# Earlier first transfers, a later place for the expert weights, and 110 warm-up products in a ViT tower kernel

### What is the reference?

```python
y = conv3x3_depthwise(x) + conv_b
h = mean_pool_8x8(y).reshape(b, 64, C)
h = concatenate([cls_tok, h], axis=1)
# mixer: three stages along the 64 (+1) tokens
p = einsum('btw,wvs->btvs', layer_norm(h), W_proj)
y = p[..., 0]
for i in range(3):
    y = irfft(rfft(y, axis=1) * F[..., i], n=n, axis=1) * p[..., i + 1]
h = h + y
# experts: all 8 are computed, two are kept
xn = layer_norm(layer_norm(h))
top_p, top_i = top_k(softmax(xn @ Wg), 2)
hid = gelu(einsum('bsd,edh->bseh', xn, W1) + b1)
o = einsum('bseh,ehd->bsed', hid, W2) + b2
h = h + layer_norm(xn1 + sum(o[top_i] * conf))     # xn1: the inner normalised h
```

### What does the change do?

ScalarE no longer waits for the constants before it issues its half of tile 0. SyncE issues tile 2 of x ahead of the expert weights instead of behind them. Rows 2 and 3 change places in the ring. There are 110 warm-up products instead of 90, and the scheduler's estimate of one falls from 240 to 200 ns; the estimates of some loads change too. `SUM_TILES` is empty, so the paths that it guards, an adding DMA among them, issue nothing.

```diff
-ROW_PLACE = {r: n for n, r in enumerate(KEPT_ROWS + (3, 2, 4, 5, 6))}
+ROW_PLACE = {r: n for n, r in enumerate(KEPT_ROWS + (2, 3, 4, 5, 6))}
 LOAD_ORDER = (1, 3, 2, 4, 5, 6, 0, 7)
+SUM_TILES = ()
...
-WARM = 90
+WARM = 110
...
-            put("DMA", 1750 if t or r != LOAD_ORDER[0] else 3500, 0, "load_x", t, r, after)
+            put("DMA", 1750 if t else 1600, 0, "load_x", t, r, after)
...
         if t == 0:
-            put("DMA", 3300, 0, "load_mixer")
-        if t == 1:
+            put("DMA", 3800, 0, "load_mixer")
+        if t == 2:
             for e in range(NE):
-                put("DMA", 1500, 0, "load_w", 0, e)
+                put("DMA", 1700, 0, "load_w", 0, e)
...
-        put("PE", 240, 1000, "warm", 0, n, [("cls_copy", 0, 0), ("cls_proj", 0, 0)])
+        put("PE", 200, 1000, "warm", 0, n, [("cls_copy", 0, 0), ("cls_proj", 0, 0)])
...
-            load_tile(1)
+            for t in (1, 2):
+                load_tile(t)
             for e in range(NE):
                 eng.dma_start(w1_stage[:, e, :], w1[:, e, :]).then_inc(w1_loaded[e], 16)
                 eng.dma_start(w2s[:, e, :, :], w2[:, e, :, :]).then_inc(w2_loaded[e], 16)
...
-            for t in range(2, TILES):
+            for t in range(3, TILES):
                 load_tile(t)
...
-            eng.wait_ge(S["consts_loaded"], CONSTS)
             for r in LOAD_ORDER:
                 load_half(eng, 0, r, 1, P // 2, BLOCKS // 2)
```

More of the change, by code:

```diff
@@ L54 @@
 KEPT_ROWS = (0, 1, 7)
-ROW_PLACE = {r: n for n, r in enumerate(KEPT_ROWS + (3, 2, 4, 5, 6))}
+ROW_PLACE = {r: n for n, r in enumerate(KEPT_ROWS + (2, 3, 4, 5, 6))}
 LOAD_ORDER = (1, 3, 2, 4, 5, 6, 0, 7)
+LOAD_SOME = (1, 2, 0, 7)
+SUMMED = ((1, 3), (2, 4), (1, 5), (2, 6))
+SUM_TILES = ()
 ROW_PLAN = ((1, 3), (2, 4), (1, 5), (2, 6), (1, 2))
 ROW_AFTER = {2: (0,), 3: (1,), 4: (2, 3)}
-ROW_ADDS = len(ROW_PLAN)
 COL_ADDS = 4
@@ L77, in plain, with loaded, row_adds, added @@
     return GROUP_TILES[g] == 1
+def loaded(t):
+    return LOAD_SOME if t in SUM_TILES else LOAD_ORDER
+def row_adds(t):
+    return range(len(SUMMED) if t in SUM_TILES else 0, len(ROW_PLAN))
+def added(t, n):
+    return sum(len(row_adds(u)) for u in range(t)) + row_adds(t).index(n) + 1
 def place(t, r):
-    return (POOL * t + ROW_PLACE[r]) % RING
+    return (sum(len(loaded(u)) for u in range(t)) + ROW_PLACE[r]) % RING
 def place_users(n):
-    return [(t, r) for t in range(TILES) for r in LOAD_ORDER if place(t, r) == n]
+    return [(t, r) for t in range(TILES) for r in loaded(t) if place(t, r) == n]
 def last_user(t, r):
@@ L100, in landings, with sums_landed, freed_by @@
     return sum(2 if plain(GROUP_OF[u]) else 1 for u, _ in users[:users.index((t, r)) + 1])
-def adds_until_free(t, r):
-    return ROW_ADDS * t + max(n for n, (_, src) in enumerate(ROW_PLAN) if src == r) + 1
+def sums_landed(t, n):
+    dst = SUMMED[n][0]
+    users = [u for u in SUM_TILES if u < t and any(place(u, r) == place(t, dst) for r, _ in SUMMED)]
+    return 2 * len(users) + n // 2 + 1
+def freed_by(t, r):
+    return max(n for n, (_, src) in enumerate(ROW_PLAN) if src == r)
 def columns(g):
@@ L148, in stage_graph @@
     for t in range(TILES):
-        for r in LOAD_ORDER:
+        for r in loaded(t):
             after, prev = [], last_user(t, r)
@@ L152, in stage_graph @@
                 u, q = prev
-                after = [("terms", u, TERM_OPS - 1)] if q in KEPT_ROWS else \
-                    [("rows", u, adds_until_free(u, q) - ROW_ADDS * u - 1)]
-            put("DMA", 1750 if t or r != LOAD_ORDER[0] else 3500, 0, "load_x", t, r, after)
+                after = [("terms", u, TERM_OPS - 1)] if q in KEPT_ROWS else [("rows", u, freed_by(u, q))]
+            put("DMA", 1750 if t else 1600, 0, "load_x", t, r, after)
+        for n, (dst, src) in enumerate(SUMMED if t in SUM_TILES else ()):
+            put(f"LAG{t}_{n}", 3000 if n < 2 else 9000, 0, f"landed{t}_{n}", t, n,
+                [("load_x", t, dst) if n < 2 else ("issue_sum", t, n - 2)])
+            put(f"SUM{t}_{n}", 9000, 0, f"load_sum{t}_{n}", t, n, [("issue_sum", t, n)])
         if t == 0:
-            put("DMA", 3300, 0, "load_mixer")
-        if t == 1:
+            put("DMA", 3800, 0, "load_mixer")
+        if t == 2:
             for e in range(NE):
-                put("DMA", 1500, 0, "load_w", 0, e)
+                put("DMA", 1700, 0, "load_w", 0, e)
     first = -20
@@ L186, in stage_graph @@
         for t in range(GROUP_START[g], last_t + 1):
-            for n, (dst, src) in enumerate(ROW_PLAN):
-                put("DVE", 1225, w, "rows", t, n,
-                    [("load_x", t, dst), ("load_x", t, src)] + [("rows", t, b) for b in ROW_AFTER.get(n, ())])
+            for n in range(len(SUMMED)) if t in SUM_TILES else ():
+                put("POOL", 950, w - 9, "issue_sum", t, n, [(f"landed{t}_{n}", t, n)])
+            for n in row_adds(t):
+                dst, src = ROW_PLAN[n]
+                after = [("load_x", t, dst), ("load_x", t, src)] + [("rows", t, b) for b in ROW_AFTER.get(n, ())] \
+                    if t not in SUM_TILES else [(f"load_sum{t}_{b}", t, b) for b in range(len(SUMMED))]
+                put("DVE", 1225, w, "rows", t, n, after)
             for n in range(COL_ADDS):
                 put("DVE", (1350, 960, 560, 560)[n], w, "cols", t, n,
-                    [("cols", t, n - 1)] if n else [("rows", t, ROW_ADDS - 1), ("load_x", t, 0), ("load_x", t, 7)])
+                    [("cols", t, n - 1)] if n else [("rows", t, len(ROW_PLAN) - 1), ("load_x", t, 0), ("load_x", t, 7)])
             for n in range(WHOLE_ADDS):
@@ L493, in build @@
         x_row = [sem(f"x_row{n}") for n in range(RING)]
+        x_sum = {}
         w1_loaded = [sem(f"w1_loaded{e}") for e in range(NE)]
@@ L539, in load_tile @@
                     elif prev:
-                        eng.wait_ge(S["rows_added"], adds_until_free(*prev))
+                        eng.wait_ge(S["rows_added"], added(prev[0], freed_by(*prev)))
                     if plain(g):
@@ L632, in _ @@
                         .then_inc(S["w1_lo_ready"], 1)
+                if stage == "issue_sum":
+                    dst, src = SUMMED[k]
+                    first = GROUP_START[GROUP_OF[g]] * IMG * NWIN
+                    half = g - GROUP_START[GROUP_OF[g]]
+                    if k < 2:
+                        eng.wait_ge(x_row[place(g, dst)], XROW * landings(g, dst))
+                    else:
+                        eng.wait_ge(x_sum[place(g, dst)], XROW * sums_landed(g, k - 2))
+                    eng.dma_start(xb[:, place(g, dst), :],
+                                  windows[first:first + BLOCKS, src, half * HALF:(half + 1) * HALF],
+                                  accum_op=ALU.add).then_inc(x_sum[place(g, dst)], XROW)
                 if stage == "std0":
@@ L1102, in add_rows @@
                 for before in ROW_AFTER.get(n, ()):
-                    eng.wait_ge(S["rows_added"], ROW_ADDS * t + before + 1)
-                if n not in ROW_AFTER:
+                    if before in row_adds(t):
+                        eng.wait_ge(S["rows_added"], added(t, before))
+                if t in SUM_TILES:
+                    for last in (2, 3):
+                        eng.wait_ge(x_sum[place(t, SUMMED[last][0])], XROW * sums_landed(t, last))
+                elif n not in ROW_AFTER:
                     landed(t, dst)
-                if src > 2:
+                if src > 2 and t not in SUM_TILES:
                     landed(t, src)
@@ L1113, in add_columns @@
                 if n == 0:
-                    eng.wait_ge(S["rows_added"], ROW_ADDS * (t + 1))
+                    eng.wait_ge(S["rows_added"], added(t, len(ROW_PLAN) - 1))
                     landed(t, 0)
```

### What does the profiler show before the change?

The page is one execution under the profiler, slowest core; times in us unless marked ns, Lnnn a source line. Parts: engine busy times, 40 slices in busy tenths (PEclk is TensorE's granted clock), DMA queues, the critical chain, the costliest instruction groups (busy, mean ns, idle before and its releaser), DMA issues.

```text
span 279.5 us, 4706 instructions; the slowest of 8 cores (270.7 to 279.5 us)
## 1 busy us (share of the span) xinstructions
PE 226.6 (81%) x1655; PEld 205.3 (73%) x1655; DVE 177.8 (64%) x482; ACT 110.0 (39%) x307; POOL 96.2 (34%) x122
## 2 busy tenths in 40 slices
PE   0599059968779999388999987998999799999960
PEld 0269059857669877277989976987998679988950
DVE  0406687479679988979997899999833433422000
ACT  0070010250177430035643337555324753676850
POOL 0009410296229970500322161633112431223533
PEclk9999755598999999869999997999998999999995
DMA  2999999999696591069395049300000010000000
GB/s 81 205 262 255 354 327 284 319 292 327 219 286 253 165 405 46 1 193 403 84 390 135 2 118 246 89 19 2 1 2 0 0 22 0 2 0 0 2 19 11
DMA packets 15783, 40.70 MB, mean 146 GB/s; under 512 B 3056, under 2 KB 5136, under 8 KB 15760
## 3 DMA queue, kind: packets, MB, share of 16 engines
q1 hardware_dynamic: 13904, 37.77, 43.5%
q10 hardware_dynamic: 1856, 2.63, 3.9%
HBM read 39.86 MB, written 0.53 MB: 145 GB/s over the span
## 4 chain that ended last, share of the span: by engine, by line
PE 53%; DVE 14%; ACT 8%; DMA 8%; issue 6%; POOL 6%; ACTq 2%; SPq 2%; POOLq 0%; DVEq 0%
PE bank L657 52%; DMA xb<-in_x 6%; ACT hid L859 4%; DVE xb L1127 3%; POOL acc L643 3%; DVE prod L1226 2%; POOL rstd L574 2%; SPq L549 2%; DVE prod L1218 2%; ACTq L524 2%; DMA ln_bc<-in_ln_b 1%; ACT scaled L859 1%; ACT xn_f L859 1%; DVE eq L1066 1%; ACTq L1004 1%
## 5 line engine op out<-in xcount | busy, mean ns | idle before, releaser
L859 ACT ACTIVATE hid<-bank,b1s 128x256 f32<-128x256 f32 (+2 forms) x160 | 57.0, 437 | 42.5 <-PE bank L657 42.0
L657 PE MATMUL bank<-w2s,hid 128*128 128x128 f32 x512 | 65.2, 276 | 1.4 <-ACT scaled L859 1.3
L657 PEld LDWEIGHTS bank<-w2s,hid 128*128 128x128 f32 x512 | 60.9, 192 | 2.7 <-ACT hid L859 1.6
L643 POOL TENSOR_TENSOR acc<-acc,scaled 128x256 f32<-128x256 f32 (+1 forms) x40 | 33.2, 829 | 82.1 <-ACT scaled L859 80.8
L1109 DVE TENSOR_TENSOR xb<-xb 128x1024 f32<-128x1024 f32 x40 | 51.0, 1312 | 9.8 <-DMA xb<-in_x 9.4
L657 PE MATMUL bank<-spread_sb,terms 128*128 128x128 f32 (+5 forms) x180 | 29.7, 329 | 5.9 <-DVE terms L1155 5.8
L657 PEld LDWEIGHTS bank<-spread_sb,terms 128*128 128x128 f32 (+1 forms) x180 | 27.7, 231 | 7.5 <-DVE terms L1155 6.4
L1127 DVE TENSOR_TENSOR xb<-xb 128x384 f32<-128x384 f32 (+2 forms) x32 | 30.7, 958 | 3.3 <-DMA xb<-in_x 2.6
L657 PE MATMUL bank<-xn_hi,w_hi 128*128 128x256 f32 x96 | 31.9, 332 | 0.6 <-ACT hid L859 0.6
L657 PE MATMUL bank<-xn_lo,w_hi 128*128 128x256 f32 x96 | 27.9, 290 | 0.0
L657 PE MATMUL bank<-xn_hi,w_lo 128*128 128x256 f32 x96 | 27.8, 290 | 0.0
(11 more groups left out here) (129 smaller groups left out, 302.2 us busy)
## 6 DMA issues: line engine op xcount, KB each, us to landing
xb<-in_x SPq DMA_DIRECT2D x48, 512.0 KB, 10.1
xb<-in_x SPq DMA_DIRECT2D x24, 256.0 KB, 7.2
xb<-in_x ACTq DMA_DIRECT2D x8, 256.0 KB, 12.0
w_stage<-in_w SPq DMA_DIRECT2D x8, 256.0 KB, 14.0
w2s<-in_w SPq DMA_DIRECT2D x8, 256.0 KB, 13.7
spread_sb<-in_spread SPq DMA_DIRECT2D x1, 736.0 KB, 17.6
out_dram<-ot ACTq DMA_DIRECT2D x6, 64.0 KB, 2.2
hid<-in_w_proj SPq DMA_DIRECT2D x1, 256.0 KB, 5.1
```

The costliest lines, as they stand in the source:

```text
L643: eng.tensor_tensor(acc[:, g % 2, 0:nt], acc[:, g % 2, 0:nt], scaled[:, k % 2, 0:nt, :], ALU.add)\
L657: return nc.tensor.matmul(o, lhsT, rhs, start=start, stop=stop)
L859: return nc.scalar.activation(o, i, f, **kw)
```

### How long did it take before?

| what | us |
|---|---|
| time, median of 3 runs | 282.04 (281.53 to 283.21) |
| the profiled execution | 281.5, its slowest core's span 279.5 |
| spans of the 8 cores in it | 270.7 to 279.5 |
| TensorE busy | 226.6 (81%) |
| VectorE / ScalarE / GpSimd busy | 177.8 / 110.0 / 96.2 |
| read from HBM by one core | 39.86 MB, 145 GB/s over the span |

### What happened to the run time?

Change in run time: -2.8%.

The changed kernel is faster: the ratio to the kernel before is 0.9722, with a 95% interval of 0.9648 to 0.9797. Three of its executions took 274.69, 275.43 and 275.94 us, against a median of 282.62 us before. Two further executions, at 288.2 us, had two cores of one die at a granted clock of 0.86 against some 0.95 on the others; the comparison leaves them out. The profiled execution took 275.43 us, and its cores span 269.1 to 273.4 us (270.7 to 279.5 before).

The account below looks back on a forecast made before the run. The prediction took tile 0 to bound the kernel where the change acts, and TensorE the rest. Its terms summed as 282.0 - 4 - 2 - 1.5 + 0.5 = 275.0 us, with a range of 269.0 to 281.5 us.

Parts of the forecast that it names:

- Step 1: Tile 0's load: issuing ScalarE's half at once uses idle transfer time, tile 0 complete some 5 us sooner, 4 us kept.
- Step 2: Tile 0's conv on TensorE: earlier tile 0 and more warm-up products hold the clock; 4 us at half chance, so 2 us.
- Step 3: Tile 2 lands ahead of the weights, VectorE begins it sooner; 1.5 us taken from TensorE's gap at 112 to 119 us.
- Step 4: Warm-up on TensorE: twenty more products fill idle places and cost about 0.5 us on the path.
- The way to a slower kernel: Tile 2's second row awaits a buffer, transfers run dry, late weights hold up group 0's chain; about 8 us lost, 286 us.

### Why was the prediction right in its sum and wrong in its terms?

The forecast of 275.0 us, with a range of 269.0 to 281.5 us, holds the measured 274.7 to 275.9 us, and the direction was right. The terms behind it were not: those of 4 and 2 us measure nothing in the time, and the one that I gave 1.5 us holds the cause. That the sum came out is luck.

**The main cause.** The expert weights stand behind tile 2 of x instead of ahead of it, in SyncE's queue and in the order that the scheduler derives. With the weights put back behind tile 1 in both, and everything else of the change kept, the kernel takes 281.72 us, a ratio of 0.9999 (0.9958 to 1.0040) against 0.9722 for the whole change. The move does two things. It takes GpSimd's eight weight splits out of group 0's mixer chain, where they slowed VectorE's sums from 0.29 to as much as 1.35 us each (1.94 us for a pair); the chain fell from 15.4 to 10.8 us. And it has tile 2 in place when VectorE gets to it. The first without the second was not enough: the changed order with the old transfers took 280.98 us (0.9968, 0.9918 to 1.0017), since VectorE waited 9.5 us for tile 2. Later splits in the old kernel shortened the chain to 9.6 us and still gave 286.36 us (1.0138): VectorE waited 4.1 us for tile 2, and the splits then stood ahead of group 1's chain. Whether the early tile 2 would do without the shorter chain is not shown, since the new transfers were never run with the old order. Nor was the move made alone in the kernel before: the gain needs it, but that it suffices is not shown.

**Step 1, tile 0 complete 5 us sooner by the early half, 4 us kept: wrong.** I took the 26% busy DMA engines of the first 7 us for idle transfer time that could be used. That was one core, and the lowest of the eight; their median was 48%. The rate over the first 28 us did not rise (medians of the cores 209 GB/s before, 197 after), tile 0 had landed at 29.3 us instead of 28.3 us, and its column adds began at 30.9 us instead of 28.4 us. The constants came 12.4 us later, not 2. The early issue alone gave 1.0016 (0.9973 to 1.0058), and the change without it 0.9755, which its interval does not part from 0.9722.

**Step 2, 2 us by a higher clock in tile 0's conv: right about the conv, of no worth for the time.** The conv fell from 8.29 to 5.78 us on the slowest cores, and to 4.5 to 4.8 us on the six others, near the 4 us that I had put for full clock. Only two cores had taken 8.29 us before; the other six took 5.4 to 6.0 us. Not an earlier tile 0 but the late constants did it: they push the warm-up products to 30.7 to 39.1 us, right ahead of the conv. With only the early issue undone the conv is back at 8.3 us on all eight cores, starts 3.2 us earlier in the median core, and is copied at 44.0 us instead of 43.8.

**Step 3, tile 2 ahead of the weights, 1.5 us out of TensorE's gap at 112 to 119 us: the mechanism in part, the size and the place wrong.** On the slowest cores TensorE was busy for 2.04 us of that stretch before and 2.43 us after. The longest idle time ahead of group 1's first expert product was 4.3 us before and 5.2 us after in the median core: the gap stayed. I had the earlier tile 2, but saw nothing of the splits beside group 0's chain, though the timeline of before showed them and the slow sums. The median core ends 3.9 us sooner. Of that, 2.0 us are there at group 1's first expert product; the other 1.9 us come behind it, and they go with the new order. From that product to the end it takes 151.3 us before, 151.6 us with the early issue alone and 151.0 us with later splits in the old kernel; it takes 149.4 us in the changed kernel, 149.1 us with its early issue undone and 148.9 us with the new order and both transfers where they were. With the weights put back behind tile 1, which gives a third order, it takes 150.6 us. Which stages give these 1.9 us was not settled. The slowest core gains 6.1 us, 2.2 more than the median one, because the cores end closer together. In the timed executions the slowest core ended 4.0 to 4.3 us behind the median one in the kernel before (means of two sets of nine), and 2.6 us behind it in the changed kernel (mean of three). It is 1.7 us with the early issue undone (four executions) and 2.4 us with the weights put back behind tile 1 (ten), where the median core is 2.0 us later than before and the time no better. So the closer finish needs neither the early issue nor the weights' new place, and its cause stays open.

**Step 4, 0.5 us lost to 20 more products: no cost measured.** Without the last 20 the time was 275.48 us (ratio 0.9752, 0.9686 to 0.9818). They delay group 0's first expert product by 3.7 us, yet group 1's stays where it is.

**The way to a slower kernel**, transfers that run dry behind tile 0's terms and weights that come too late, did not happen: the DMA engines are 100 to 102% busy in every stretch of 7 us from 28 to 63 us.

**Why the gain at h1 shrank.** Group 0's h1, the mixer's result, comes 6.5 us sooner and group 1's conv 6.4 us, but group 1's first expert product only 2.0 us. The splits have not gone, only moved. The changed kernel's chain of waits, ahead of group 1's mixer, passes through them:

```profile
86.31 3.68 POOL w_lo L666 x3
89.99 1.31 POOL cls_hid L662
91.31 1.65 POOL rstd L609
```

GpSimd works in order, so group 1's `rstd`, a step of its first norm, stands behind three splits. From the copy of group 1's conv to its first expert product it takes 30.7 to 31.2 us where the splits run beside group 0's chain (the kernel before, the early issue alone, the weights put back behind tile 1). It takes 35.0 to 37.6 us where they come behind that chain (the changed kernel 35.3 us, the early issue undone 35.5 us, the new order alone 35.0 us, later splits in the old kernel 37.6 us). How much of the 4.4 us the splits explain by themselves was not tried.

### What carries over to other kernels?

A low DMA share at the start is no free bandwidth: read it on all cores, see first whether the rate rises, and see what small transfer lands last once bulk is issued beside it. When two engines read SBUF side by side, look for one operation that takes different times in one trace (here 0.49 and 1.94 us for the same pair), and move the work that is not urgent out of the chain. Where a static order and a queue of transfers are changed together, test each alone: here the order alone brought nothing clear of the noise, and the whole change brought 2.8%. The transfers alone were not run, and that test is missing.

### What did the runs show of the hardware?

- GpSimd's work slows VectorE's sums of two SBUF operands: 288 ns without it, and 754 ns as a mean of the six in group 0's chain, of which the last two ran when the splits were over (core 3 before; the longest took 1.35 us), while VectorE's products with one operand in PSUM (`prod<-bank,filt_re`, 0.42 us) stay the same. With the splits moved away, by whatever edit, the six took 288 ns on that form in every such run.
- Bulk on ScalarE's queue delays small transfers on SyncE's: the last constant took 12.8 us to land instead of 3.7 us. With only that early issue taken back, the first use of the constants is at 9.4 us again instead of 21.6 us. The Trainium skill's "DMA: Bandwidth & Descriptors", section "Queues, rings and completion order", says that each DMA engine takes its queues in turn, packet by packet; the late landing fits that, but no run here tells it from other causes.
- The granted clock can fall while TensorE is busy. On core 1 of the changed kernel TensorE runs without a break from the warm-up products (31.5 us) into the conv (39.8 us). It is busy for 6.94 of 7 us at full clock, and the clock then falls to half (0.51 is the mean of the second stretch) while it is still busy:

```profile
38.00:45.00 7.00, 6.94 (x58) 6.44 (x58) 5.57 (x13) 0.63 (x3) 4.74 (x7) 1.00 0.99 335
45.00:48.50 3.50, 3.50 (x13) 2.47 (x13) 2.06 (x14) 1.05 (x5) 0.54 (x1) 0.51 1.03 332
```

On all eight cores a fall begins between 41.7 and 45.1 us, on three of them after a pause of 0.33 to 0.90 us ahead of the conv, on five without one.
